# Products grouped by width behind waits of their own, and GpSimd's Newton steps moved between two remainders

## The chip, the cores and the metric

The kernel runs on 1 core of one Trainium2 chip. The metric is device time in microseconds (us), the median of several executions. Engines are named as the profile names them: PE is TensorE (PEld its weight loads), DVE is VectorE, ACT is ScalarE, POOL is GpSimd, SP is SyncE, whose queue issues most of the transfers.

## The reference

Two layers over 4096 nodes with 256 features. All matrices are fp32.

```python
def _L0_gnn_ref(x, adj, W, b):
    agg = jnp.matmul(adj, x)
    out = jnp.matmul(agg, W.T) + b
    return jax.nn.relu(out)
...
    q = x @ Wq.T + bq
    k = x @ Wk.T + bk
    v = x @ Wv.T + bv
    scale = 1.0 / jnp.sqrt(jnp.asarray(q.shape[-1], q.dtype))
    a = q @ k.T * scale + spatial_encoding + edge_encoding
    attn = jax.nn.softmax(a, axis=-1)
    return attn @ v
...
    x = _layernorm(x + _L0_gnn_ref(x, adj, ...), axis=-1)
    x = _layernorm(x + _L1_gnn_ref(x, adj, adj, ...), axis=-1)
```

## The kernel before, in words

**Precision.** Every product of two fp32 matrices is made from parts: a rounded part ("hi") and the remainder ("lo", the whole minus hi). ScalarE writes the rounded parts, VectorE and GpSimd subtract to get the remainders. Left hi meets right hi and right lo at once, because the two right parts lie side by side: a matmul of 512 columns. Left lo meets right hi: a matmul of 256 columns into the upper half of the same bank. So each 128 x 128 block of the left operand costs one matmul of 512 and one of 256 columns, called a pair here.

**Layer 1.** `adj` comes in 32 row tiles of 4 chunks; a chunk holds 8 blocks. ScalarE rounds a chunk, VectorE takes its remainder (`a_ready`), and `aggregate` on TensorE runs its 8 pairs. After each row tile VectorE adds the bias and x, and takes the norm's statistics; GpSimd turns the variance into `rstd` by three Newton steps of four tiny operations each (`newton_a`, `rstd`) from VectorE's first guess (`guess`), and scales the tile (`normed`).

**Between the layers** x1 is transposed and z (the query side of the scores, folded into one product) and v are projected, 512-column matmuls for z, 256-column ones for v.

**Layer 2.** A step handles one of 32 row tiles t. `score` gives four chunks of 1024 scores each (12 matmuls of 512 columns). VectorE adds `adj` and finds the maximum (L936), and from four chunks the bias of the exponential, `exp_bias` (L951). ScalarE exponentiates (L746), SyncE deals each chunk out to another layout (`dealt`, four transfers of a chunk, L364), VectorE transposes it (`transpose_p`, L958, into `pT`). Each chunk then splits into two pieces: ScalarE rounds both (L753, `pT_hi`), GpSimd takes the remainder of the even piece (`pT_lo` on GpSimd, L1174), VectorE that of the odd piece (`pT_lo` on VectorE, L806). `attend` on TensorE multiplies a piece of 4 blocks, 4 pairs; it lags the scores by part of a step. `pT` is a single buffer, so a transpose also waits for both remainders of the chunk before it (`chunk_ready`). When a row tile's products are done, VectorE scales by the sum, adds the residual, takes the statistics and the guess (L802), and GpSimd's `finish` makes the Newton steps (from L1106 to L1114), scales the tile (L1119) and stores it to `out` (L1168).

**Order.** Every engine's list is written by hand, loops included; there is no scheduler. VectorE's `step` has transposes 0 to 3 of tile t, the remainders between them, the four additions of `adj` for tile t+1, and the residual and statistics of tile t-1 after transpose 1. GpSimd's list is remainders and `finish` of tile t-1, in the order that the change moves.

## Time and profile before

| | |
|---|---|
| median of 3 runs | 1208.03 us (1207.43 to 1208.35) |
| the profiled execution | 1209.78 us, its span 1208.1 us |
| mean granted TensorE clock | 0.992 of full speed |
| busy in the span | TensorE 97%, its weight loads 83%, VectorE 67%, ScalarE 41%, GpSimd 50% |
| layer 1 | about 36 to 393 us |
| layer 2 | from about 449 us on |

Busy is the time in which an engine had an instruction in flight. Matmuls overlap their neighbours, so TensorE's share says only that something was always in flight; how fast it streams is read from how many matmuls start in a stretch. A time in a row is measured from the start of the span.

### The profile page before, as it was taken

The page shows a single profiled execution, that of the slowest core. Times are in us where ns is not written, and L with a number is a line of the kernel's source. Part 1 is how long each engine was busy: PE and PEld are TensorE (multiplying, and loading weights), DVE is VectorE, ACT ScalarE, POOL GpSimd, SP SyncE. Part 2 cuts the span into 40 slices and gives each one's busy share as a digit, 9 for nine tenths or more (in the row PEclk, how much of TensorE's full clock was granted, in tenths as well). Part 3 has the DMA queues.
Part 4 walks back from the last instruction along what each step waited for, and adds up shares of the span by engine and source line. Part 5 has one row for each costly group of instructions (what it writes and reads, how often), then busy time and mean ns, then how long its engine had stood idle before and what let it go on. Part 6 is the DMA issues. An engine that isn't in the chain of part 4 may idle for free.

```text
span 1208.1 us, 22226 instructions
## 1 busy us (share of the span) xinstructions
PE 1172.8 (97%) x6266; PEld 999.5 (83%) x6266; DVE 810.7 (67%) x1384; ACT 496.5 (41%) x741; POOL 600.5 (50%) x1086
## 2 busy tenths in 40 slices
PE   7999999999999998999999999999999999999985
PEld 7888888888888876888888888888888888888864
DVE  6766556656655885767667767767767767767764
ACT  6533433433332762443443343343343343343341
POOL 0277777777778520343444444444444444443443
PEclk9999999999999999999999999999999999999997
DMA  8666676676664688799899899789898789888872
GB/s 263 217 218 222 231 226 216 222 234 213 223 231 150 174 236 213 199 215 208 189 210 213 192 216 206 200 219 205 201 214 217 194 213 211 200 211 210 205 168 50
DMA packets 153000, 249.33 MB, mean 206 GB/s; under 512 B 16560, under 2 KB 111536, under 8 KB 152976
## 3 DMA queue, kind: packets, MB, share of 16 engines
q1 hardware_dynamic: 148416, 236.58, 75.2%
q0 software_dynamic: 4560, 12.46, 3.2%
q8 instruction: 12, 0.20, 0.1%
q14 instruction: 12, 0.10, 0.0%
HBM read 160.89 MB, written 20.97 MB: 151 GB/s over the span
## 4 chain that ended last, share of the span: by engine, by line
PE 55%; DVE 1%; issue 1%; POOL 1%; DMA 0%; ACT 0%; SPq 0%; ACTq 0%; DVEq 0%; POOLq 0%
PE o_bank L581 18%; PE o_bank L583 9%; PE s_pair L410 9%; PE s_pair L412 9%; PE s_pair L411 9%; DVE pT_split L806 0%; DMA dealt<-scores 0%; POOL pT_split L1174 0%; PE t_bank L569 0%; ACT pT_split L753 0%; DVE pT L958 0%; DVE scores L936 0%; SPq L364 0%; POOL normed L1119 0%; DVE pT_last L958 0%
## 5 line engine op out<-in xcount | busy, mean ns | idle before, releaser
L581 PE MATMUL o_bank<-rhs_split,pT_split 128*128 128x512 f32 x1024 | 366.4, 396 | 10.7 <-DVE pT_split L806 6.4
L1174 POOL TENSOR_TENSOR pT_split<-pT,pT_split 128x512 fp32r<-128x512 f32 x126 | 163.2, 1295 | 375.9 <-ACT pT_split L753 375.1
L473 PE MATMUL o_bank<-rhs_split,a_split 128*128 128x512 f32 x1024 | 321.7, 395 | 0.0
L583 PE MATMUL o_bank<-rhs_split,pT_split 128*128 128x256 f32 x1024 | 288.4, 282 | 0.0
L753 ACT ACTIVATE pT_split<-pT 128x512 fp32r<-128x512 f32 x252 | 145.4, 624 | 328.0 <-DVE pT L958 323.7
L581 PEld LDWEIGHTS o_bank<-rhs_split,pT_split 128*128 128x128 f32 x1024 | 193.5, 189 | 58.8 <-POOL pT_split L1174 12.7
L476 PEld LDWEIGHTS o_bank<-rhs_split,a_split 128*128 128x128 f32 x1024 | 192.4, 188 | 45.5
L679 ACT ACTIVATE a_split<-a_raw 128x1024 fp32r<-128x1024 f32 x128 | 135.5, 1061 | 207.8 <-DMA a_raw<-in_adjT 161.9
L806 DVE TENSOR_TENSOR pT_split<-pT,pT_split 128x512 fp32r<-128x512 f32 x126 | 128.8, 1022 | 118.9 <-ACT pT_split L753 118.9
L410 PE MATMUL s_pair<-x1T_split,z_tile 128*128 128x512 f32 x512 | 206.8, 404 | 1.7 <-DVE row_max_of L936 1.0
L958 DVE STREAM_TRANSPOSE pT<-dealt 128x1024 f32<-128x1024 f32 x126 | 156.5, 1242 | 74.3 <-DMA dealt<-scores 69.4
L412 PE MATMUL s_pair<-x1T_split,z_tile 128*128 128x512 f32 x512 | 204.2, 399 | 0.0
L411 PE MATMUL s_pair<-x1T_split,z_tile 128*128 128x512 f32 x512 | 203.9, 398 | 0.0
L476 PE MATMUL o_bank<-rhs_split,a_split 128*128 128x256 f32 x1024 | 201.2, 278 | 0.0
L583 PEld LDWEIGHTS o_bank<-rhs_split,pT_split 128*128 128x128 f32 x1024 | 195.3, 191 | 5.0
L746 ACT ACTIVATE scores<-scores,exp_bias 128x1024 f32<-128x1024 f32 x128 | 145.8, 1141 | 110.4 <-DVE exp_bias L951 110.4
L936 DVE CUSTOM_DVE_ANT_0 scores<-s_pair,adj_ring 128x1024 f32<-128x1024 f32 x128 | 155.5, 1215 | 10.9 <-DMA adj_ring<-in_adj 7.7
L473 PEld LDWEIGHTS o_bank<-rhs_split,a_split 128*128 128x128 f32 x1024 | 155.9, 189 | 0.0
L806 DVE TENSOR_TENSOR a_split<-a_raw,a_split 128x1024 fp32r<-128x1024 f32 x128 | 148.5, 1220 | 1.5 <-ACT a_split L679 1.4
L410 PEld LDWEIGHTS s_pair<-x1T_split,z_tile 128*128 128x128 f32 x512 | 96.2, 188 | 24.7 <-DVE row_max_of L936 1.3
L412 PEld LDWEIGHTS s_pair<-x1T_split,z_tile 128*128 128x128 f32 x512 | 96.2, 188 | 24.6
L411 PEld LDWEIGHTS s_pair<-x1T_split,z_tile 128*128 128x128 f32 x512 | 96.5, 189 | 18.9
(111 smaller groups left out, 1081.2 us busy)
## 6 DMA issues: line engine op xcount, KB each, us to landing
a_raw<-in_adjT SPq DMA_DIRECT2D x128, 512.0 KB, 6.0
adj_ring<-in_adj SPq DMA_DIRECT2D x128, 512.0 KB, 5.3
dealt<-scores SPq DMA_DIRECT2D x512, 128.0 KB, 4.1
z_scratch<-z_stage SPq DMA_DIRECT2D x32, 256.0 KB, 3.2
z_tile<-z_scratch SPq DMA_DIRECT2D x32, 256.0 KB, 4.1
x_raw<-in_xT SPq DMA_DIRECT2D x8, 512.0 KB, 4.3
resid<-in_x SPq DMA_DIRECT2D x32, 128.0 KB, 2.3
x_scratch<-normed POOLq DMA_DIRECT2D x32, 128.0 KB, 2.3
```

Source lines behind the costliest of these rows:

```text
L410: pe.matmul(bank, left(HI), right(HI), start=first, stop=False)
L411: pe.matmul(bank, left(HI), right(LO), start=False, stop=False)
L412: return pe.matmul(bank, left(LO), right(HI), start=False, stop=last)
L473: pe.matmul(o_bank[slot][:, :], a_split[:, slot, c, HI, cols], rhs_split[:, jt, :, :], start=(jt == 0), stop=False)
L476: done = pe.matmul(o_bank[slot][:, D:2 * D], a_split[:, slot, c, LO, cols], rhs_split[:, jt, HI, :], start=False, stop=(jt == TILES - 1))
L581: pe.matmul(o_bank[slot][:, :], pT_split[:, piece % 4, HI, k, :], rhs_split[:, jt, :, :], start=(jt == 0), stop=False)
L583: done = pe.matmul(o_bank[slot][:, D:2 * D], pT_split[:, piece % 4, LO, k, :], rhs_split[:, jt, HI, :], start=False, stop=(jt == TILES - 1))
L746: act.activation(s, s, ACT.Exp, bias=exp_bias[:, slot, :], scale=2.0, accum_out=row_sum_of[:, slot, c:c + 1]).then_inc(p_ready, 1)
L806: return dve.tensor_tensor(out, whole, hi.bitcast(F32), ALU.subtract)
L936: dve.tensor_tensor_reduce(out=scores[:, slot, c * SCW:(c + 1) * SCW], in0=s_pair[c % 2].rearrange("p b n -> p (b n)"), in1=adj_ring[:, c ...
L958: dve.transpose(turned[:, :, :].rearrange("p w (q i) -> p q w i", q=QUADS), dealt[:, c % DR].rearrange("p q (w i) -> p q w i", i=S)).then_ ...
L1174: pool.tensor_tensor(pT_split[:, PP * c % 4, LO], turned[:, 0:GT], pT_split[:, PP * c % 4, HI].bitcast(F32), ALU.subtract).then_inc(pT_lo_ ...
```

## The change

Three edits. (1) `aggregate`: of each chunk the 8 matmuls of 512 columns come first, then the 8 of 256; before, they alternated two by two. (2) `attend`: of each piece the 4 matmuls of 512 columns come first, behind a wait for the rounded part alone, then the 4 of 256 columns behind a wait for that piece's remainder (GpSimd's for the even piece, VectorE's for the odd one). Before, they alternated one by one, behind one wait per chunk for both remainders. (3) GpSimd: the Newton steps of `finish` become a function of their own and run between the remainders of chunks 1 and 2; scaling and store follow the remainder of chunk 2. Before, Newton steps, scaling and store all came between the remainders of chunks 2 and 3. For the last tile and in layer 1 the order on GpSimd stays.

```diff
--- before.py
+++ after.py
@@ -464,17 +464,13 @@
                     if first:
                         pe.wait_ge(y_ready, 2 * GROUPS * (c + 1) // AC)
                     pe.wait_ge(a_ready, AC * t + c + 1)
-                    for j in range(0, JA, 2):
-                        for part in (HI, LO):
-                            for jj in (j, j + 1):
-                                jt = c * JA + jj
-                                cols = slice(jj * P, (jj + 1) * P)
-                                if part == HI:
-                                    pe.matmul(o_bank[slot][:, :], a_split[:, slot, c, HI, cols],
-                                              rhs_split[:, jt, :, :], start=(jt == 0), stop=False)
-                                else:
-                                    done = pe.matmul(o_bank[slot][:, D:2 * D], a_split[:, slot, c, LO, cols],
-                                                     rhs_split[:, jt, HI, :], start=False, stop=(jt == TILES - 1))
+                    for j in range(JA):
+                        pe.matmul(o_bank[slot][:, :], a_split[:, slot, c, HI, j * P:(j + 1) * P],
+                                  rhs_split[:, c * JA + j, :, :], start=(c == 0 and j == 0), stop=False)
+                    for j in range(JA):
+                        done = pe.matmul(o_bank[slot][:, D:2 * D], a_split[:, slot, c, LO, j * P:(j + 1) * P],
+                                         rhs_split[:, c * JA + j, HI, :], start=False,
+                                         stop=(c == AC - 1 and j == JA - 1))
                     done.then_inc(a_used, 1)
 
             aggregate(0, 0, False, first=True)
@@ -574,14 +570,16 @@
                 t = 2 * i + slot
                 if c == 0:
                     need(pe, o_read, t - 1)
-                chunk_ready(pe, t, c)
                 for piece in range(PP * c, PP * (c + 1)):
+                    need(pe, pT_hi, HC * t + piece + 1)
                     for k in range(GT):
-                        jt = piece * GT + k
-                        pe.matmul(o_bank[slot][:, :], pT_split[:, piece % 4, HI, k, :], rhs_split[:, jt, :, :],
-                                  start=(jt == 0), stop=False)
+                        pe.matmul(o_bank[slot][:, :], pT_split[:, piece % 4, HI, k, :],
+                                  rhs_split[:, piece * GT + k, :, :], start=(piece == 0 and k == 0), stop=False)
+                    need(pe, pT_lo_dve if piece % PP else pT_lo_pool, SC * t + c + 1)
+                    for k in range(GT):
                         done = pe.matmul(o_bank[slot][:, D:2 * D], pT_split[:, piece % 4, LO, k, :],
-                                         rhs_split[:, jt, HI, :], start=False, stop=(jt == TILES - 1))
+                                         rhs_split[:, piece * GT + k, HI, :], start=False,
+                                         stop=(piece == HC - 1 and k == GT - 1))
                     done.then_inc(pv_done, 1)
 
             pe.wait_ge(zv_ready, 4 * (GROUPS - 1))
@@ -1096,7 +1094,7 @@
         def _(pool):
             pool.wait_ge(const_loaded, 80)
 
-            def normalise(n, slot):
+            def newton(n, slot):
 
 
                 hold(pool, "gpsimd", ln_seed, n + 1)
@@ -1115,6 +1113,8 @@
                     r = rstd[:, :]
                     if k < NEWTON_STEPS - 1:
                         pool.wait_ge(ln_newton, before + 4)
+
+            def scale_rows(n, slot):
                 hold(pool, "gpsimd", ln_newton, 4 * NEWTON_STEPS * (n + 1))
                 pool.tensor_scalar(normed[:, slot, :], acc[:, slot, :], mean_var[:, slot, 0:1], rstd[:, :],
                                    ALU.subtract, ALU.mult).then_inc(ln_done, 1)
@@ -1124,7 +1124,8 @@
                 if again:
                     pool.wait_ge(x1_stored[slot], 16 * i)
                     pool.wait_ge(x1b_stored[slot], 16 * i)
-                normalise(t, slot)
+                newton(t, slot)
+                scale_rows(t, slot)
                 pool.wait_ge(ln_done, t + 1)
                 pool.tensor_tensor(x1b[:, slot, :], normed[:, slot, :], bv_all[:, :], ALU.add).then_inc(x1b_ready, 1)
                 pool.dma_start(x1_dram[t], normed[:, slot, :]).then_inc(x1_stored[slot], 16)
@@ -1163,7 +1164,7 @@
                 t = 2 * i + slot
                 if again:
                     pool.wait_ge(out_stored[slot], 16 * i)
-                normalise(TILES + t, slot)
+                scale_rows(TILES + t, slot)
                 hold(pool, "gpsimd", ln_done, TILES + t + 1)
                 pool.dma_start(out[t], normed[:, slot, :]).then_inc(out_stored[slot], 16)
 
@@ -1174,33 +1175,26 @@
                 pool.tensor_tensor(pT_split[:, PP * c % 4, LO], turned[:, 0:GT],
                                    pT_split[:, PP * c % 4, HI].bitcast(F32), ALU.subtract).then_inc(pT_lo_pool, 1)
 
-            def pieces(t):
-                for c in range(SC - 1):
-                    pT_lo(t, c)
-
-            pieces(0)
-            pT_lo(0, 3)
-            pieces(1)
-            finish(0, 0, False)
-            pT_lo(1, 3)
-            pieces(2)
-            finish(0, 1, False)
-            pT_lo(2, 3)
-            pieces(3)
-            finish(1, 0, True)
-            pT_lo(3, 3)
+            def turn(t, i, slot, again):
+                pT_lo(t, 0)
+                pT_lo(t, 1)
+                newton(TILES + 2 * i + slot, slot)
+                pT_lo(t, 2)
+                finish(i, slot, again)
+                pT_lo(t, 3)
+
+            for c in range(SC):
+                pT_lo(0, c)
+            turn(1, 0, 0, False)
+            turn(2, 0, 1, False)
+            turn(3, 1, 0, True)
             with pool.Fori(2, TILES // 2 - 1) as i:
-                pieces(2 * i)
-                finish(i - 1, 1, True)
-                pT_lo(2 * i, 3)
-                pieces(2 * i + 1)
-                finish(i, 0, True)
-                pT_lo(2 * i + 1, 3)
-            pieces(TILES - 2)
-            finish(TILES // 2 - 2, 1, True)
-            pT_lo(TILES - 2, 3)
+                turn(2 * i, i - 1, 1, True)
+                turn(2 * i + 1, i, 0, True)
+            turn(TILES - 2, TILES // 2 - 2, 1, True)
             for c in range(SC):
                 pT_lo(TILES - 1, c, pT_last[c % 2])
+            newton(2 * TILES - 2, 0)
             finish(TILES // 2 - 1, 0, True)
             pool.wait_ge(out_stored[0], 16 * TILES // 2)
             pool.wait_ge(out_stored[1], 16 * (TILES // 2 - 1))
```

TensorE in a layer-1 chunk, before; the rows are one whole chunk behind its wait:

```order
L473 MATMUL o_bank<-rhs_split,a_split 128x512 [waits a_ready]
L473 MATMUL o_bank<-rhs_split,a_split 128x512
L476 MATMUL o_bank<-rhs_split,a_split 128x256 x2
L473 MATMUL o_bank<-rhs_split,a_split 128x512 x2
L476 MATMUL o_bank<-rhs_split,a_split 128x256 x2
L473 MATMUL o_bank<-rhs_split,a_split 128x512 x2
L476 MATMUL o_bank<-rhs_split,a_split 128x256 x2
L473 MATMUL o_bank<-rhs_split,a_split 128x512 x2
L476 MATMUL o_bank<-rhs_split,a_split 128x256 x2
```

and now two chunks:

```order
L468 MATMUL o_bank<-rhs_split,a_split 128x512 [waits a_ready]
L468 MATMUL o_bank<-rhs_split,a_split 128x512 x7
L471 MATMUL o_bank<-rhs_split,a_split 128x256 x8
L468 MATMUL o_bank<-rhs_split,a_split 128x512 [waits a_ready]
L468 MATMUL o_bank<-rhs_split,a_split 128x512 x7
L471 MATMUL o_bank<-rhs_split,a_split 128x256 x8
```

The same 16 matmuls stand behind the same wait, in two runs.

TensorE in a layer-2 chunk, before, the first 12 of its 16 matmuls:

```order
L581 MATMUL o_bank<-rhs_split,pT_split 128x512 [waits pT_lo_dve,pT_lo_pool]
L583 MATMUL o_bank<-rhs_split,pT_split 128x256
L581 MATMUL o_bank<-rhs_split,pT_split 128x512
L583 MATMUL o_bank<-rhs_split,pT_split 128x256
L581 MATMUL o_bank<-rhs_split,pT_split 128x512
L583 MATMUL o_bank<-rhs_split,pT_split 128x256
L581 MATMUL o_bank<-rhs_split,pT_split 128x512
L583 MATMUL o_bank<-rhs_split,pT_split 128x256
L581 MATMUL o_bank<-rhs_split,pT_split 128x512
L583 MATMUL o_bank<-rhs_split,pT_split 128x256
L581 MATMUL o_bank<-rhs_split,pT_split 128x512
L583 MATMUL o_bank<-rhs_split,pT_split 128x256
```

and now the whole chunk, both pieces:

```order
L576 MATMUL o_bank<-rhs_split,pT_split 128x512 [waits pT_hi]
L576 MATMUL o_bank<-rhs_split,pT_split 128x512 x3
L247 REGISTER_ALU
L580 MATMUL o_bank<-rhs_split,pT_split 128x256 [waits pT_lo_pool]
L580 MATMUL o_bank<-rhs_split,pT_split 128x256 x3
L247 REGISTER_ALU
L576 MATMUL o_bank<-rhs_split,pT_split 128x512 [waits pT_hi]
L576 MATMUL o_bank<-rhs_split,pT_split 128x512 x3
L580 MATMUL o_bank<-rhs_split,pT_split 128x256 [waits pT_lo_dve]
L580 MATMUL o_bank<-rhs_split,pT_split 128x256 x3
```

One place with two waits became four places with one wait each; the first is for the rounded part only.

GpSimd in the loop of layer 2, one tile, before. `pT_split` rows are the remainders of chunks 0 to 3, `newton_a` and `rstd` the Newton steps (12 rows, of which the first and the last stand here), `normed` the scaling; rows that only compute an address are left out:

```order
L1174 TENSOR_TENSOR pT_split<-pT,pT_split 128x512 [waits pT_hi]
L1174 TENSOR_TENSOR pT_split<-pT,pT_split 128x512 [waits pT_hi]
L1174 TENSOR_TENSOR pT_split<-pT,pT_split 128x512 [waits pT_hi]
L1106 TENSOR_TENSOR newton_a<-guess 128x1 [waits ln_seed]
...
L1114 TENSOR_TENSOR rstd<-rstd,newton_a 128x1 [waits ln_newton]
L1119 TENSOR_SCALAR normed<-acc,mean_var,rstd 128x256 [waits ln_newton]
L1168 DMA out<-normed 128x256
L1174 TENSOR_TENSOR pT_split<-pT,pT_split 128x512 [waits pT_hi]
```

and now:

```order
L1175 TENSOR_TENSOR pT_split<-pT,pT_split 128x512 [waits pT_hi]
L1175 TENSOR_TENSOR pT_split<-pT,pT_split 128x512 [waits pT_hi]
L1104 TENSOR_TENSOR newton_a<-guess 128x1 [waits ln_seed]
...
L1112 TENSOR_TENSOR rstd<-rstd,newton_a 128x1 [waits ln_newton]
L1175 TENSOR_TENSOR pT_split<-pT,pT_split 128x512 [waits pT_hi]
L1119 TENSOR_SCALAR normed<-acc,mean_var,rstd 128x256 [waits ln_newton]
L1169 DMA out<-normed 128x256
L1175 TENSOR_TENSOR pT_split<-pT,pT_split 128x512 [waits pT_hi]
```

The Newton steps moved ahead of the third remainder, scaling and store stayed between the third and the fourth.

Step t in what follows is the stretch that begins with transpose 0 of tile t.

## Rows read from the trace of the kernel before

**Rows 1.** The page, busy time of the engines: us (share of span) x instructions.

```profile
PE 1172.8 (97%) x6266; PEld 999.5 (83%) x6266; DVE 810.7 (67%) x1384; ACT 496.5 (41%) x741; POOL 600.5 (50%) x1086
```

**Rows 2.** The waits of TensorE over the whole span: us, times, longest.

```profile
PE o_bank L581 <- DVE pT_split L806: 6.4, 4, 3.9
```

**Rows 3.** Two stretches, TensorE alone: busy (x matmuls), clock, DMA share, GB/s.

```profile
14.00:29.00 15.00, 15.00 (x128) 1.00 0.92 308
100.00:300.00 200.00, 200.00 (x1151) 1.00 0.68 223
```

**Rows 4.** TensorE in order of time, projection of z: start, us.

```profile
424.14 0.40 PE L410 MATMUL s_pair<-x1T_split,w_split 128*128 128x512 f32 x1
...
426.22 0.92 PE L501 MATMUL t_bank<-ident,x_group 128*128 128x128 f32 x7
```

**Rows 5.** The waits of VectorE, 490 to 1150 us: us, times, longest.

```profile
DVE pT L958 <- DMA dealt<-scores: 64.9, 29, 3.1
...
DVE scores L936 <- PE s_pair L412: 0.5, 2, 0.3
```

**Rows 6.** All engines in order of time, one step: start, us [idle before <-releaser].

```profile
890.73 0.15 DVE L802 TENSOR_SCALAR guess<-half_bits 128x1 int32<-128x1 int32 x1
...
890.82 0.69 DVE L806 TENSOR_TENSOR pT_split<-pT,pT_split 128x512 fp32r<-128x512 f32 x1
...
893.93 1.16 ACT L753 ACTIVATE pT_split<-pT 128x512 fp32r<-128x512 f32 x2 [4.03 <-DVE pT L958]
...
894.64 1.29 POOL L1174 TENSOR_TENSOR pT_split<-pT,pT_split 128x512 fp32r<-128x512 f32 x1 [3.89 <-ACT pT_split L753]
...
895.12 1.36 DVE L806 TENSOR_TENSOR pT_split<-pT,pT_split 128x512 fp32r<-128x512 f32 x1 [1.30 <-ACT pT_split L753]
...
895.88 0.64 POOL L1106 TENSOR_TENSOR newton_a<-guess 128x1 f32<-128x1 f32 x1
...
898.13 0.16 DVE L951 TENSOR_TENSOR exp_bias<-c_all,row_max 128x1 f32<-128x1 f32 x1
...
899.66 2.50 SPq L364 DMA_DIRECT2D dealt<-scores  x4
...
899.68 0.19 POOL L1114 TENSOR_TENSOR rstd<-rstd,newton_a 128x1 f32<-128x1 f32 x1
...
901.25 0.40 PE L410 MATMUL s_pair<-x1T_split,z_tile 128*128 128x512 f32 x1
...
902.06 0.63 POOL L1168 DMA_DIRECT2D out<-normed  x1 [0.75 <-POOL normed L1119]
...
902.73 1.31 POOL L1174 TENSOR_TENSOR pT_split<-pT,pT_split 128x512 fp32r<-128x512 f32 x1
...
904.09 0.49 PE L581 MATMUL o_bank<-rhs_split,pT_split 128*128 128x512 f32 x1
...
905.10 1.25 DVE L958 STREAM_TRANSPOSE pT<-dealt 128x1024 f32<-128x1024 f32 x1 [2.12 <-DMA dealt<-scores]
```

**Rows 7.** VectorE, the transposes that open steps 1, 10 and 29.

```profile
493.61 1.25 DVE L958 STREAM_TRANSPOSE pT<-dealt 128x1024 f32<-128x1024 f32 x1 [1.79 <-DMA dealt<-scores]
...
700.67 1.25 DVE L958 STREAM_TRANSPOSE pT<-dealt 128x1024 f32<-128x1024 f32 x1 [2.41 <-DMA dealt<-scores]
...
1132.33 1.25 DVE L958 STREAM_TRANSPOSE pT<-dealt 128x1024 f32<-128x1024 f32 x1 [2.28 <-DMA dealt<-scores]
```

**Rows 8.** DMA queues, 903.4 to 905.1 us: packets, MB, share of 16 engines.

```profile
q0 software_dynamic: 47, 0.13, 27.5%
```

**Rows 9.** VectorE and GpSimd at the end, in order of time.

```profile
1190.53 1.30 POOL L1174 TENSOR_TENSOR pT_split<-pT_last,pT_split 128x512 fp32r<-128x512 f32 x1 [2.69 <-ACT pT_split L753]
...
1191.01 1.37 DVE L806 TENSOR_TENSOR pT_split<-pT_last,pT_split 128x512 fp32r<-128x512 f32 x1 [0.97 <-ACT pT_split L753]
...
1195.98 1.22 POOL L1119 TENSOR_SCALAR normed<-acc,mean_var,rstd 128x256 f32<-128x256 f32 x1 [0.22 <-POOL rstd L1114]
...
1198.24 0.15 DVE L1080 TENSOR_SCALAR half_var<-var_eps 128x1 f32<-128x1 f32 x1
```

## Prediction, made before the changed kernel ran

> **What bounds the kernel now.** I read the waits first, then counts of matmuls in stretches, then one step of the second layer in order of time. TensorE has a matmul in flight for 97% of the span [rows 1]. Its longest single wait on a second-layer product is the 3.9 us before the second chunk of the first row tile, and all four such waits on VectorE's remainders come to 6.4 us [rows 2]. The reader could conclude that TensorE alone sets the time. The first layer bears that out. In 200 us there are 1151 matmuls, one per 0.174 us, at the full granted clock of 1.00 (the higher of its two levels, 2.4 GHz), so a pair of 512 and 256 columns takes 0.348 us [rows 3].
>
> The second layer is different. In 660 us of it VectorE waited for TensorE 2 times, 0.5 us in total, but 29 times for the landing of `dealt`, 64.9 us [rows 5]. One step in order of time shows the loop that this closes [rows 6]: VectorE's `exp_bias` (starts 898.13), ScalarE's first exp, SyncE's four stores into `dealt` (from 899.66), the landing, VectorE's transpose (905.10), its further work in a fixed order, and the next `exp_bias`. The transposes that open a step start at 493.61, 700.67 and 1132.33 [rows 7]: 9 steps of 23.0 us, then 19 of 22.72 us. At 904.09 TensorE begins chunk 3 just after GpSimd's remainder of it ended (902.73 + 1.31 = 904.04) [rows 6]. So in the later steps two chains are tied: TensorE's products, with almost no slack, and this VectorE/DMA loop, which does not wait for TensorE at all. Anything that lengthens the loop lengthens the kernel; TensorE being early does not shorten it.
>
> **Layer 1: the new order of products.** No instruction is added; 1024 pairs change order, from 2 and 2 to 8 and 8. The trace shows two long runs of one width. In the projection of y, 256 after 256, 128 matmuls are counted in 15 us, about two of which began before the stretch: 15/126 = 0.119 us each [rows 3]. In the projection of z, 512 after 512, nine starts lie between 424.14 and 426.22: 0.231 us each [rows 4]. A chunk is now 16 x 0.174 = 2.784 us; with the run rates it is 8 x 0.231 + 8 x 0.119 = 2.800 us. That is +0.016 us x 128 chunks = +2.1 us. Bounds: the scores stream 12 matmuls of 512 columns in 904.09 - 901.25 = 2.84 us, 0.237 each [rows 6], and with that a chunk costs +0.064, +8.2 us in all; if order means nothing, 0. I take +2.1, because the moving rows here lie together as in the projection of z. The cover to name is none: TensorE has no idle time in this stretch.
>
> The Trainium skill, page "TensorE: Matmul & The Clock Gate", section "Back-to-back issue gap", gives an isolated gap of N/2.4 + 2.5 ns whatever stands before it, some 216 and 109 ns; by that rule, an estimate, the reorder would cost 0 and not 2.1 us.
>
> **Layer 2: the waits of TensorE.** Before, a chunk of 16 products waited for both remainders; now four products need only the rounded part, the next four GpSimd's remainder, and so on. TensorE gets more slack: chunk 3 need no longer wait for the remainder that ended at 904.04. That a met wait costs nothing shows in the first layer, where each chunk has one and the mean stays 0.174 us [rows 3]. The 3.9 us stall near the front shrinks, by about the 1.8 us that lie between GpSimd's start (894.64, the rounding done) and the end of VectorE's remainder (895.12 + 1.36) of one chunk [rows 6]. But the next `exp_bias` and `dealt` do not follow from these products, so I book nothing for it: TensorE just arrives earlier and waits later. Behind each waiting matmul stand the next scores, for which VectorE waited 0.5 us in all [rows 5].
>
> **Layer 2: GpSimd's Newton steps.** They need VectorE's seed (`guess`, ends 890.73 + 0.15 = 890.88) and stood after the remainder of chunk 2. Now they stand before it. Their first instruction cannot start in earnest before VectorE's subtraction (890.82 + 0.69 = 891.51) has ended, as at 895.88, where it took 0.64 until VectorE's ended at 896.48 [rows 6]. From there the twelve took until 899.68 + 0.19 = 899.87, which is 3.39 us. So they end at 891.51 + 3.39 = 894.90. The remainder of chunk 2, which started at 894.64 once its rounded part was ready (the first of ScalarE's two, 893.93 and some 0.6), starts at 894.92 instead: +0.28. What stands behind it? VectorE's own remainder of the same chunk, issued at 895.12, took 1.36 and not 0.69: it ended 0.55 after GpSimd's (894.64 + 1.29 = 895.93). It is thus blocked while GpSimd's subtraction runs, and moves by the same +0.28, with `exp_bias`, the exp, the stores and the next transpose behind it. This is on the loop: 29 steps x 0.28 = +8.1 us if nothing is given back.
>
> What may give back: the store of `out`. It is issued at 902.06, and in the 1.7 us before the transpose the software queue takes 27.5% of the 16 engines [rows 8], 0.47 us, just when the last `dealt` is landing. Now scaling and store come straight after chunk 2: scaling from 896.2 (1.2 us and perhaps 0.5 blocked), the issue 0.75 later, 898.6, some 3.4 us earlier, ahead of the four stores. The gain lies between 0 and 0.47 us per step; I take 0.20, less than half, since the last `dealt` also has its own latency (from the last issue, 902.16, to 905.08). Net +0.08 x 29 = +2.3 us, with bounds 29 x (0.28 - 0.47) = -5.5 and +8.1. GpSimd's last remainder of the tile, done near 902 instead of 904.04, gains 2 us of slack and the loop nothing, for the transpose waits for `dealt`. VectorE's last remainder (0.69 now) will meet it and take some 1.3; VectorE idles 2.1 us ahead of the transpose [rows 6], which hides it.
>
> **The end.** The last chunk's products started when VectorE's remainder was done, 1191.01 + 1.37 = 1192.38, and took 8 x 0.348 = 2.8. Now the first four can start when GpSimd's remainder does (1190.53), its remainder ends 1191.83, and the rest follows: 1190.53 + 0.93 = 1191.46, wait to 1191.83, + 0.47 + 0.93 + 0.47 = 1193.7 against 1195.2, 1.5 us earlier. VectorE's last Newton steps wait for GpSimd's scaling of the tile before, which ends at 1195.98 + 1.22 = 1197.20, and start now at 1198.24 [rows 9]. So at most 1.0 us is gained: -1.0.
>
> **Sum.** The profiled execution took 1209.8 us (span 1208.1), the median of the runs is 1208.0, 1.8 lower. +2.1 + 2.3 - 1.0 = +3.4: 1213.2 against 1209.8, or 1211.5 against the median. A change under 0.2% (2.4 us) cannot be told from none here.
>
> **Rivals.**
> *GpSimd's detour does not reach the loop and the layer 2 loop gets shorter (faster).* The give-back is nearer 0.40 than 0.20, or VectorE's subtraction of chunk 2 (issued 895.12) gets in before GpSimd's, since only 0.2 us separate them, and then takes 0.69. For it: the first nine steps were 0.3 us longer than the later ones [rows 7], so the landing does vary with what shares the time. Price: 29 x (0.28 - 0.40) = -3.5, with +0 to +2.1 and -1.0: about -3.5, 1204.5. It decides from a give-back above 0.28. The Trainium skill, "SBUF — State Buffer", section "Who interferes with whom", says of a VectorE instruction with two SBUF inputs that whichever engine issues first takes the shared pair for the whole instruction; by it the order of those two starts turns the sign of this term, and the 1.36 against 0.69 above agrees with it.
> *It all but cancels (within 0.2%).* The order of products costs nothing, loop and tail as in the sum or slightly better: +0.5 - 1.0, near 1208. For it: only 0.016 us per chunk separates the orders.
> *The loop takes the whole 0.28 (much slower).* The earlier `out` store delays the first `dealt` as much as it frees the last; with 512-column runs at 0.237: +8.1 + 2.1 to 8.2 - 1.0, 1217 to 1223. Against it: both need the far end of a bound.
>
> **Chances.** The sum above 0.42, the faster rival 0.22, cancelling 0.20, much slower 0.16. The range that leaves about 2 in 10 out is 1204 to 1219; the likeliest case alone spans 1210 to 1214.5. Within 0.2% takes the cancelling case and an edge of the sum: 0.30. Faster 0.24, slower 0.46.
>
> **What would show it.** Right: first-layer chunks near 2.80 us; GpSimd's chunk-2 remainder starting 0.25 to 0.3 later after the seed than now and VectorE's with it; the time from seed to `exp_bias` 7.5 us instead of 7.25; the last issue to the last landing of `dealt` near 2.7 instead of 2.9; no wait of TensorE on a remainder in the steady steps. Wrong: if VectorE's chunk-2 subtraction takes 0.69, if the steps come out under 22.72 us, or if 256-column runs keep to 0.115.

## The result, and the profile after

The changed kernel takes 1213.59 us (median of 6 runs, 1212.09 to 1215.13), the kernel before 1207.53 us (6 runs in all, 1205.58 to 1208.35). The ratio is 1.0055, 95% interval 1.0042 to 1.0068: slower by 0.55%, and above the 0.2% that can be told from no change. The profiled execution took 1215.0 us, its span 1213.3 us at a mean granted clock of 0.992, against a span of 1208.1 before: +5.2 us.

The page hardly tells where they went. This is its first line of the changed kernel (us, share of the span, instructions):

```profile
PE 1179.1 (97%) x6266; PEld 1004.4 (83%) x6266; DVE 837.1 (69%) x1384; ACT 496.2 (41%) x741; POOL 605.5 (50%) x1086
```

As many instructions on each engine as in [rows 1]; VectorE is busy 26 us longer, because some of its subtractions take longer. The opening transposes of the steps say more. These are those of steps 1, 10 and 29, the same three as in [rows 7]:

```profile
492.34 1.25 DVE L956 STREAM_TRANSPOSE pT<-dealt 128x1024 f32<-128x1024 f32 x1 [0.18 <-DMA dealt<-scores]
...
699.19 1.25 DVE L956 STREAM_TRANSPOSE pT<-dealt 128x1024 f32<-128x1024 f32 x1 [1.84 <-DMA dealt<-scores]
...
1137.59 1.25 DVE L956 STREAM_TRANSPOSE pT<-dealt 128x1024 f32<-128x1024 f32 x1 [1.57 <-DMA dealt<-scores]
```

Step 1 opens 1.27 us earlier than before (493.61), step 29 opens 5.26 us later (1132.33). So 28 steps gave 6.53 us, 0.233 each: (1137.59 - 492.34)/28 = 23.04 us against (1132.33 - 493.61)/28 = 22.81. The rest of the +5.2: -1.3 up to step 1, -0.5 over steps 29 and 30, +0.5 from the last opening transpose to the end (both taken up below).

**One step after, in order of time** (start, us, what; in brackets the idle time before and what ended it), the same step as in [rows 6]; it opens at 883.42:

```profile
889.73 1.15 ACT L751 ACTIVATE pT_split<-pT 128x512 fp32r<-128x512 f32 x2 [3.80 <-DVE pT L956]
...
891.71 0.15 DVE L800 TENSOR_SCALAR guess<-half_bits 128x1 int32<-128x1 int32 x1
891.81 0.69 DVE L804 TENSOR_TENSOR pT_split<-pT,pT_split 128x512 fp32r<-128x512 f32 x1
892.04 0.51 POOL L1104 TENSOR_TENSOR newton_a<-guess 128x1 f32<-128x1 f32 x1 [0.32 <-DVE guess L800]
...
894.91 1.16 ACT L751 ACTIVATE pT_split<-pT 128x512 fp32r<-128x512 f32 x2 [4.03 <-DVE pT L956]
...
895.69 0.19 POOL L1112 TENSOR_TENSOR rstd<-rstd,newton_a 128x1 f32<-128x1 f32 x1
895.83 1.28 POOL L1175 TENSOR_TENSOR pT_split<-pT,pT_split 128x512 fp32r<-128x512 f32 x1
896.10 1.56 DVE L804 TENSOR_TENSOR pT_split<-pT,pT_split 128x512 fp32r<-128x512 f32 x1 [1.30 <-ACT pT_split L751]
...
899.32 0.16 DVE L949 TENSOR_TENSOR exp_bias<-c_all,row_max 128x1 f32<-128x1 f32 x1
...
899.50 0.63 POOL L1169 DMA_DIRECT2D out<-normed  x1 [0.74 <-POOL normed L1119]
...
900.85 2.50 SPq L364 DMA_DIRECT2D dealt<-scores  x4
...
903.62 0.37 SPq L373 DMA_DIRECT2D z_tile<-z_scratch  x1
```

The reader is to see the Newton steps fill GpSimd from 892.04 to 895.88. Its remainder of chunk 2 starts 4.12 us after the seed (895.83 - 891.71) instead of 3.91 (894.64 - 890.73), and VectorE's own remainder, though issued no later (4.39 after the seed both times), takes 1.56 instead of 1.36 us. `exp_bias` starts 7.61 instead of 7.40 us after the seed.

Over the whole second layer VectorE waits less for the landing, since its remainder of chunk 3 now meets GpSimd's and takes 1.37 us instead of 0.69, within that wait; a wait for TensorE's scores is no longer among the answer's rows. From 490 to 1150 us, total, times, longest, beside [rows 5]:

```profile
DVE pT L956 <- DMA dealt<-scores: 46.2, 29, 2.1
```

The waits of TensorE on a part of `pT_split` over the whole span were 6.4 us on VectorE's remainders [rows 2] and one of 4.3 us on GpSimd's, which ends at 1177.5; now they are 6.9 us in all. First that one before, then after:

```profile
PE o_bank L581 <- POOL pT_split L1174: 4.3, 1, 4.3
```

```profile
PE o_bank L576 <- ACT pT_split L751: 5.0, 3, 3.1
...
PE o_bank L580 <- POOL pT_split L1175: 1.9, 3, 1.1
```

**The products.** TensorE in the first layer, two chunks in a row (as against the mixed pairs in [rows 3]):

```profile
100.07 2.00 PE L468 MATMUL o_bank<-rhs_split,a_split 128*128 128x512 f32 x8
101.91 1.12 PE L471 MATMUL o_bank<-rhs_split,a_split 128*128 128x256 f32 x8
102.86 2.00 PE L468 MATMUL o_bank<-rhs_split,a_split 128*128 128x512 f32 x8
104.70 1.12 PE L471 MATMUL o_bank<-rhs_split,a_split 128*128 128x256 f32 x8
```

A chunk takes 2.79 us (102.86 - 100.07). In the second layer TensorE's own step, from one tile's first score product to the next, is to be read where it waits for nothing; first before, then after:

```profile
816.30 0.48 PE L410 MATMUL s_pair<-x1T_split,z_tile 128*128 128x512 f32 x1
...
838.95 0.48 PE L410 MATMUL s_pair<-x1T_split,z_tile 128*128 128x512 f32 x1
```

```profile
702.58 0.48 PE L410 MATMUL s_pair<-x1T_split,z_tile 128*128 128x512 f32 x1
...
725.36 0.48 PE L410 MATMUL s_pair<-x1T_split,z_tile 128*128 128x512 f32 x1
```

That is 22.65 us before and 22.78 after. The new order costs TensorE 0.13 us a step (0.004 us for each of its 32 pairs), covered by the loop, which takes 23.04 us.

### The profile page after: what moved, and what is told of

Its sections match the earlier page's. It is cut to its first block and busy times, and to the rows that moved or that the text cites. A ratio compares the mean times of both kernels' runs of the same rounds, so it can differ in the third digit from the quotient of the medians.

```text
span 1213.3 us, 22325 instructions
## 1 busy us (share of the span) xinstructions
PE 1179.1 (97%) x6266; PEld 1004.4 (83%) x6266; DVE 837.1 (69%) x1384; ACT 496.2 (41%) x741; POOL 605.5 (50%) x1086
## 5 line engine op out<-in xcount | busy, mean ns | idle before, releaser
L576 PE MATMUL o_bank<-rhs_split,pT_split 128*128 128x512 f32 x1024 | 282.2, 397 | 5.0 <-ACT pT_split L751 5.0
L468 PE MATMUL o_bank<-rhs_split,a_split 128*128 128x512 f32 x1024 | 256.6, 392 | 0.0
L804 DVE TENSOR_TENSOR pT_split<-pT,pT_split 128x512 fp32r<-128x512 f32 x126 | 155.8, 1237 | 118.8 <-ACT pT_split L751 118.8
L576 PEld LDWEIGHTS o_bank<-rhs_split,pT_split 128*128 128x128 f32 x1024 | 185.0, 191 | 40.4 <-ACT pT_split L751 4.1
L468 PEld LDWEIGHTS o_bank<-rhs_split,a_split 128*128 128x128 f32 x1024 | 184.1, 189 | 32.9
L580 PEld LDWEIGHTS o_bank<-rhs_split,pT_split 128*128 128x128 f32 x1024 | 157.6, 190 | 28.1 <-POOL pT_split L1175 6.3
L580 PE MATMUL o_bank<-rhs_split,pT_split 128*128 128x256 f32 x1024 | 165.3, 283 | 2.4 <-POOL pT_split L1175 1.9
L471 PEld LDWEIGHTS o_bank<-rhs_split,a_split 128*128 128x128 f32 x1024 | 139.7, 190 | 10.0
L471 PE MATMUL o_bank<-rhs_split,a_split 128*128 128x256 f32 x1024 | 142.8, 282 | 0.0
```

Of the source, the lines that this page charges most:

```text
L468: pe.matmul(o_bank[slot][:, :], a_split[:, slot, c, HI, j * P:(j + 1) * P], rhs_split[:, c * JA + j, :, :], start=(c == 0 and j == 0), sto ...
L471: done = pe.matmul(o_bank[slot][:, D:2 * D], a_split[:, slot, c, LO, j * P:(j + 1) * P], rhs_split[:, c * JA + j, HI, :], start=False, sto ...
L576: pe.matmul(o_bank[slot][:, :], pT_split[:, piece % 4, HI, k, :], rhs_split[:, piece * GT + k, :, :], start=(piece == 0 and k == 0), stop= ...
L580: done = pe.matmul(o_bank[slot][:, D:2 * D], pT_split[:, piece % 4, LO, k, :], rhs_split[:, piece * GT + k, HI, :], start=False, stop=(pie ...
L804: return dve.tensor_tensor(out, whole, hi.bitcast(F32), ALU.subtract)
```

## The experiments

Twelve kernels ran, each in five rounds against the kernel before. Two theories stood at first. **L**: the loop takes on what the early Newton steps add, through VectorE's blocked subtraction. **P**: the order of the products costs the time on TensorE. For all of them, means over steps 1 to 28, worked out from each trace, in us from the step's opening transpose; "landing" is from the start of the last issue of `dealt` of chunk 0 to its landing, "TensorE" its own step where it waits for nothing. TensorE enters the steps with a lead, so the loop's step can be longer than TensorE's until the lead is used up, or shorter while the loop catches up:

| kernel | exp_bias | landing | step | TensorE | ratio to before (95%) |
|---|---|---|---|---|---|
| before | 15.73 | 3.64 | 22.81 | 22.65 | 1 |
| changed | 15.91 | 3.68 | 23.04 | 22.78 | 1.0055 (1.0042 to 1.0068) |
| products only | 15.71 | 3.58 | 22.74 | 22.78 | 1.0012 (1.0003 to 1.0021) |
| GpSimd only | 15.92 | 3.67 | 23.04 | 22.65 | 1.0068 (1.0054 to 1.0081) |
| aggregation only | 15.75 | 3.58 | 22.78 | 22.65 | 1.0012 (1.0003 to 1.0021) |
| Newton after chunk 2 | 15.71 | 3.71 | 22.87 | 22.78 | 1.0015 (1.0007 to 1.0024) |
| VectorE first | 15.42 | 3.87 | 22.75 | 22.78 | 1.0016 (1.0007 to 1.0025) |
| store later | 15.92 | 3.54 | 22.91 | 22.78 | 1.0048 (1.0034 to 1.0062) |
| before, VectorE first | 15.64 | 3.47 | 22.69 | 22.65 | 1.0015 (1.0006 to 1.0024) |
| by piece, VectorE first | 15.55 | 3.61 | 22.61 | 22.65 | 0.9984 (0.9975 to 0.9993) |
| changed, z_tile later | 15.91 | 3.83 | 23.19 | 22.78 | 1.0087 (1.0073 to 1.0102) |
| by piece, plain | 15.77 | 3.67 | 22.89 | 22.65 | 1.0021 (1.0012 to 1.0030) |
| by piece, VectorE first, z_tile later | 15.24 | 3.94 | 22.63 | 22.65 | 0.9974 (0.9962 to 0.9985) |
| before, thin store | 15.70 | 3.74 | 22.88 | 22.65 | 1.0030 (1.0017 to 1.0043) |

The landing of one profile is not exact: it is 3.58 in the two kernels that change only TensorE, beside 3.64, and 3.71 and 3.54 in the two variants of the changed kernel that issue `out` at about 22 us of the step. A difference of 0.17 us is 4.8 us over 28 steps. The profile of the kernel before is itself a high one: 1209.8 us, where 29 and 27 runs of it beside the kernels of this table had medians of 1206.34 and 1204.75. So the ratios, from runs on one chip, decide on differences of a few us, and the traces tell where.

### Products only, GpSimd only, aggregation only

The first has only TensorE's edits (aggregation and `attend`), the second only GpSimd's, the third only the aggregation of the first layer:

```diff
 # GpSimd only
-    pieces(t); finish(...); pT_lo(t, 3)
+    pT_lo(t, 0); pT_lo(t, 1); newton(...); pT_lo(t, 2); finish(...); pT_lo(t, 3)
```

> The two edits of TensorE alone (products by width in both layers, waits per piece); GpSimd as before. Theory L (the loop: in layer 2 the changed kernel is longer because VectorE's exp_bias comes 0.19 us later per step, behind GpSimd's chunk-2 remainder): that is gone here, steps go back to 22.8 us, the front is 1.3 us earlier as in the changed kernel, the first layer costs under 1 us; total 0 to -2 us against before (ratio 0.998 to 1.000). Rival P (the order of the products costs it: TensorE's own step grew from 22.65 to 22.78 us): +3 to +6 us, ratio 1.003 to 1.005.

> The GpSimd edit alone; TensorE's order and waits as before. Theory L: exp_bias 0.19 us later after the opening transpose in each step, steps of about 23.0 us instead of 22.8, total +5 to +7 us, ratio 1.004 to 1.006. Rival P: no change or slightly faster, since TensorE no longer waits for GpSimd's chunk-3 remainder: 0 to -1.5 us.

> The first layer's order of products alone. The trace of the changed kernel shows a chunk of 2.793 us against 2.787, +0.9 us over 128 chunks, and the second layer opening at the same time. Theory L: 0 to +1 us. The prediction's term was +2.1 us; rival P wants at least +2.

Measured: 1208.10, 1214.96 and 1207.34 us, beside 1206.34 of the kernel before in the same runs. GpSimd's edit alone has the whole slowdown (1.0068, its interval overlaps the changed kernel's), and nearly the whole lengthening of the step (+0.226 of +0.233). In that kernel VectorE's blocked subtraction reads as in the changed one (VectorE in order of time; 1.57 us), and its waits from 490 to 1150 us no longer have one for TensorE:

```profile
897.20 1.57 DVE L806 TENSOR_TENSOR pT_split<-pT,pT_split 128x512 fp32r<-128x512 f32 x1 [1.30 <-ACT pT_split L753]
```

```profile
DVE pT L958 <- DMA dealt<-scores: 47.4, 29, 2.5
```

P falls as the cause of the slowdown: all of TensorE's edits together cost 0.12%, and so does the first layer's part alone.

### Newton after chunk 2

The changed kernel, except that the twelve instructions stand behind the remainder of chunk 2 and the scaling and the store behind chunk 3:

```diff
-    newton(...)
     pT_lo(t, 2)
-    finish(i, slot, again)
+    newton(...)
     pT_lo(t, 3)
+    finish(i, slot, again)
```

> The changed kernel with GpSimd's order turned once more: remainder of chunk 2, Newton steps, remainder of chunk 3, then scaling and store. Theory L: the chunk-2 remainder is back at 12.2 us after the opening transpose, exp_bias at 15.73, steps 22.8 us or less, TensorE no longer waits for chunk 3; total -1 to -3 us against before (0.9975 to 0.999). If instead the store of out decides (it is issued here near 21.5 us of the step, after the last dealt), the last landing comes 0.2 us sooner and steps fall to 22.6, -5 us. Rival P: +3 us or more, as in the changed kernel.

Measured: 1208.27 us, 1.0015 (1.0007 to 1.0024). `exp_bias` is back at 15.71 and most of the slowdown gone, which L wanted. The gain over the kernel before that I expected did not come. `out`, now issued at 21.87 us, sped up no landing (3.71), and VectorE still waits for no scores from 490 to 1150 us: the loop, at 22.87 us, sets the step. TensorE's own 22.78 us, from the new order of products, would have left at most 0.03 us under the 22.81 of before in any case.

### VectorE first, in the changed kernel and in the one before

GpSimd's remainder of chunk 2 waits for the second rounding of the chunk also, so VectorE's subtraction, which waits for that alone, is issued first. The same edit in both kernels:

```diff
-    pool.wait_ge(pT_hi, HC * t + PP * c + 1)
+    pool.wait_ge(pT_hi, HC * t + PP * c + (2 if c in (2,) and turned is pT else 1))
```

> The changed kernel, except that GpSimd's remainder of chunk 2 of each tile (but the last) also waits until ScalarE has rounded the second piece of the chunk, so that VectorE's remainder of the same chunk is issued first. Theory L (the loop of VectorE, exp, dealt and transpose takes on what GpSimd's early Newton steps add, because VectorE's chunk-2 subtraction is blocked while GpSimd's runs): VectorE's remainder takes 0.69 instead of 1.37 us and ends about 0.8 us earlier, exp_bias starts at T0+15.1 to 15.4 instead of T0+15.92 (T0: the transpose that opens the step), and GpSimd's remainder ends at T0+14.0 to 14.6, which nobody in the loop waits for. The loop falls below TensorE's own step of 22.7 to 22.8 us and TensorE sets the time: step mean 22.75 to 22.85, 1205 to 1209 us. Rival Q (the step is lengthened by where the out store and its transfers now lie, not by the blocked subtraction): exp_bias moves but the step stays near 23.0, 1212 to 1215 us. Rival N (the one that starts first does not keep the other out; both are slowed alike): VectorE's subtraction still takes 1.2 us or more and nothing changes.

> The kernel before with one more wait: GpSimd's remainder of chunk 2 also waits for the rounding of the chunk's second piece, so that VectorE's subtraction is issued first. Theory L: VectorE's subtraction takes 0.69 us, exp_bias starts at T0+15.1 to 15.3 instead of T0+15.73; the loop would allow 22.2 to 22.4 us, and the step becomes TensorE's own 22.65, so 29 steps x (22.65 - 22.81) = about -5 us: 1201 to 1206 us. GpSimd's remainders then come later (chunk 3 near T0+22), and if TensorE waits for them the gain shrinks to 0 to -2 us. Rival N: no change of any of these, 1206 to 1209 us. Rival Q: exp_bias earlier, step unchanged at 22.8, 1207 to 1209 us.

In the changed kernel with this edit, the two subtractions of one step and `exp_bias`, in order of time:

```profile
891.26 0.69 DVE L804 TENSOR_TENSOR pT_split<-pT,pT_split 128x512 fp32r<-128x512 f32 x1 [1.30 <-ACT pT_split L751]
891.30 1.80 POOL L1175 TENSOR_TENSOR pT_split<-pT,pT_split 128x512 fp32r<-128x512 f32 x1 [0.27 <-ACT pT_split L751]
...
894.44 0.16 DVE L949 TENSOR_TENSOR exp_bias<-c_all,row_max 128x1 f32<-128x1 f32 x1
```

VectorE was 0.04 us ahead and took 0.69 us; GpSimd took 1.80 instead of 1.28 and ended 1.15 us after VectorE (893.10 - 891.95). With GpSimd ahead it was VectorE that took 1.56. Over steps 1 to 28 it is the same: VectorE starts 0.05 us ahead and the two take 0.69 and 1.80 us; in the changed kernel GpSimd starts 0.26 ahead and they take 1.57 and 1.29. So the one that starts first runs at its own speed and the other is held up until it is nearly done, and in these kernels a lead of 0.04 us decided it. The Trainium skill, page "SBUF — State Buffer", section "Who interferes with whom", has a VectorE instruction with two SBUF inputs contend with GpSimd's reads, and issue order decide who blocks; by this the trace agrees, at 0.69 and 1.80 against 1.56 and 1.28 us.

The time followed as L said: 1207.04 us, 1.0016 (1.0007 to 1.0025) instead of 1.0055, with the Newton steps still early. VectorE now waits for TensorE, 490 to 1150 us:

```profile
DVE pT L956 <- DMA dealt<-scores: 51.7, 28, 3.0
DVE scores L934 <- PE s_pair L412: 7.8, 16, 0.8
```

So the bound has moved to TensorE's own 22.78 us. Of the 0.49 us that `exp_bias` came earlier (15.42 against 15.91, those waits for scores included) the landing took back 0.19 (3.87 instead of 3.68), and the other 0.30 shortened the step, 23.04 to 22.75.

In the kernel before, the same edit gave nothing: 1206.87 beside 1204.75 us, 1.0015 (1.0006 to 1.0024), where I expected -5 us. VectorE's waits from 490 to 1150 us, and the last opening transpose, show why:

```profile
DVE pT L958 <- DMA dealt<-scores: 43.3, 24, 2.4
DVE scores L936 <- PE s_pair L412: 18.2, 41, 1.0
DVE pT L958 <- POOL pT_split L1174: 14.8, 6, 2.5
```

```profile
1173.21 1.25 DVE L958 STREAM_TRANSPOSE pT<-dealt 128x1024 f32<-128x1024 f32 x1 [4.72 <-POOL pT_split L1174]
```

The steps are at 22.69, close to TensorE's 22.65, so there was little left to win. And GpSimd, which there has Newton, scaling and store all ahead of its last remainder, was pushed 0.5 to 0.6 us later in each step: the transposes began to wait for it. In most of those 14.8 us `dealt` had not landed either; GpSimd held up the transposes of steps 25 to 30 by 0.2 to 1.0 us each, 4.0 in all, and step 31 could not open before 1173.21, while its `dealt` had landed at 1170.02, 3.2 us earlier. How much of the missing 5 us each of the two has is not settled: the profile of the kernel before took 1209.8 us, 5 us above the median of its runs beside this kernel, so the two traces cannot be set against each other that closely, and the usual step of the kernel before may well be nearer to 22.7 than to the 22.81 of its profile.

### Store later

The changed kernel with `finish` behind the remainder of chunk 3, Newton still early:

```diff
     pT_lo(t, 2)
-    finish(i, slot, again)
     pT_lo(t, 3)
+    finish(i, slot, again)
```

> The changed kernel, except that only GpSimd's scaling and its store of out stand after the remainder of chunk 3; the twelve Newton steps stay ahead of the remainder of chunk 2. Theory L: the steps stay at 22.95 to 23.1 us, since the detour (GpSimd's and VectorE's chunk-2 remainders and exp_bias 0.19 late) is untouched; 1212 to 1216 us. Rival Q (the early store of out costs the 0.2 us per step, for instance by lying with the first dealt packets): steps fall to 22.75 to 22.85, 1206 to 1209 us, with exp_bias still at T0+15.9.

Measured: 1211.22 us, 1.0048 (1.0034 to 1.0062), not to be told from the changed kernel's 1.0055 (1.0042 to 1.0068). `exp_bias` stayed at 15.92. Moving the store of `out` by 6 us, from 16.08 to 22.09, moved the time little or not at all; the Newton steps' place did it. In its one profile the landing is 0.14 shorter (3.54) and the step 0.13 (22.91, below the range expected); the other kernel with the store so late has 3.71, and the runs' intervals overlap, so a small effect of the store is neither shown nor excluded.

### What shares the landing: z_tile later, and a thin store

The prediction had counted on `out` leaving the last 1.7 us before the transpose. It left. But this is that stretch in the changed kernel (905.0 to 906.7 us; packets, MB, share of 16 engines):

```profile
q1 hardware_dynamic: 371, 0.44, 104.6%
```

And in the kernel before (903.4 to 905.1 us), where [rows 8] had the other queue's 27.5%:

```profile
q1 hardware_dynamic: 251, 0.36, 76.6%
```

76.6 + 27.5 = 104.1% before, 104.6% after (a packet counts whole where it starts, so the sum can pass 100): what `out` left was taken by SyncE's queue, which carries the awaited `dealt` and, issued right behind it, `z_tile`, `resid` and the next `dealt`. The sizes say which: in that queue the packets from 512 B to 2 KB, as `dealt` and `resid` have them, rose from 111 to 224 in the stretch, and those of 2 KB, as `z_tile` has them, fell from 118 to 104. So it was mostly `dealt` or `resid` and not `z_tile`; how much of it was the awaited `dealt` these rows do not separate. Two kernels tested whether the share matters. One moves `z_tile`'s load behind the stores of chunk 1:

```diff
     deal(t, slot, 0)
-    if ahead >= 2:
-        sp.wait_ge(s_product, SC * (t + 1))
-        sp.dma_start(z_tile[:, slot]..., z_dram[t + 2])...
     if again:
         sp.wait_ge(o_read, t - 1)
         sp.dma_start(resid[:, slot], x1b_dram[t])...
     deal(t, slot, 1)
+    if ahead >= 2:
+        sp.wait_ge(s_product, SC * (t + 1))
+        sp.dma_start(z_tile[:, slot]..., z_dram[t + 2])...
```

> The changed kernel, except that SyncE's load of z_tile, which it issues some 0.9 us behind the last of the four stores into dealt of chunk 0, stands behind the stores of chunk 1. The theory of the missing give-back (with out gone from the last 1.7 us before the transpose, the packets of z_tile take that time, so the last dealt lands no sooner): the last issue to the last landing falls from 3.68 us by 0.1 to 0.5, the step from 23.05 to between 22.78 (TensorE's own) and 22.9, and the time to 1205 to 1210 us. Rival V (the landing's latency does not depend on what shares the 16 engines there): 3.6 to 3.7 us, step 23.0 to 23.05, 1211 to 1214 us.

Measured: 1216.74 us, 1.0087 (1.0073 to 1.0102), slower still, where I expected it faster. SyncE's issues around the landing of one step:

```profile
904.96 2.49 SPq L364 DMA_DIRECT2D dealt<-scores  x4
907.64 0.45 SPq L373 DMA_DIRECT2D resid<-x_bv_scratch  x1
908.29 2.48 SPq L364 DMA_DIRECT2D dealt<-scores  x4
```

Nothing was cleared: `resid` and the next `dealt` moved up by one place each. In the changed kernel the next `dealt` began 3.85 us after the first of these four (904.70 - 900.85), here 3.33 (908.29 - 904.96). The landing grew from 3.68 to 3.83, the step by the same 0.15 to 23.19. My test was badly made for its question, but it fits the loop from its other end: 0.15 us of landing over 28 steps are 4.2 us, and the ratio rose by 0.0032, 3.9 us.

The other leaves out most of the store of `out` in the kernel before: 8 of 128 rows are written, 120 rows of every tile but the last are left out.

```diff
-    pool.dma_start(out[t], normed[:, slot, :])
+    pool.dma_start(out[t][0:8], normed[0:8, slot, :])
```

> The kernel before, but each store of out by GpSimd writes only 8 of the 128 rows (120 rows of every tile but the last are left out), at the same place in the program. It measures by itself what the store of out, issued at T0+19.6, costs the last dealt. If the prediction's give-back was real (0.2 us per step, at most 0.47), the last issue to the last landing falls from 3.64 to 3.44 or below (3.17 at the least), the steps from 22.81 to TensorE's own 22.65, and the time by 3 to 5 us, to 1201 to 1203 us. If the packets of out cost the last dealt nothing, because z_tile, resid and the next dealt fill what they leave, the landing stays at 3.55 to 3.7 us and the time within 2 us of the kernel before.

Measured: 1210.51 us, 1.0030 (1.0017 to 1.0043); landing 3.74. The last 1.7 us before one transpose (902.16 to 903.86 us):

```profile
q1 hardware_dynamic: 339, 0.44, 97.1%
q0 software_dynamic: 18, 0.00, 1.2%
```

The store is gone from the stretch and the other queue is at 97.1% instead of 76.6. The landing is no earlier, where 3.44 or less was expected, and the time no shorter. This speaks against the give-back of 0.2 us a step directly: taking the store out of its old place gained nothing. Why this kernel is even 0.3% slower is open; its landings are 0.1 us later, and nothing that ran shows what makes them so.

### By piece, with the products in turn

The candidates for a faster kernel keep the order of products of before (512 and 256 in turn), take from the change a wait for each piece, and have the Newton steps between the remainders of chunks 2 and 3, the scaling and the store behind chunk 3. The second of the three also has VectorE first, at chunks 0 and 2:

```diff
-    chunk_ready(pe, t, c)
     for piece in range(PP * c, PP * (c + 1)):
+        need(pe, pT_lo_dve if piece % PP else pT_lo_pool, SC * t + c + 1)
```

> The fastest kernel so far (products in turn, a wait for each piece, GpSimd's Newton steps between the remainders of chunks 2 and 3 and its scaling and store after chunk 3) without the extra wait that puts VectorE's subtraction first. Theory A (the gain of that kernel comes from the shorter way from transpose to exp_bias, vector first): exp_bias back at T0+15.7, steps 22.75 to 22.85, 1205 to 1207 us, level with before. Rival B (it comes from the waits by piece at the front and at the end, and from TensorE's shorter step with products in turn): steps at 22.7, 1202 to 1204 us.

> Products in the order before (512 and 256 in turn), with a wait for each piece (GpSimd's remainder for the first piece of a chunk, VectorE's for the second); GpSimd's Newton steps between the remainders of chunks 2 and 3, its scaling and store after chunk 3; and VectorE's subtraction issued first at chunks 0 and 2. Theory L: exp_bias at T0+15.0 to 15.3, no waits of TensorE on a remainder in the steady steps, step = TensorE's own 22.65 to 22.7: 1200 to 1204 us, the fastest of all. Rival (TensorE waits for GpSimd's chunk-0 or chunk-2 remainder, which now comes 0.7 us later): waits appear on the first piece of those chunks, 1206 to 1210 us. Rival (the loop is bound by the landing of dealt, not by exp_bias): exp_bias earlier, last landing not, step 22.8, 1207 us.

> The fastest kernel so far with SyncE's load of z_tile behind the stores of chunk 1. If TensorE's own step of 22.65 us is all that bounds its second layer, nothing is gained in the steady steps: 1201 to 1204 us. If the spread of the landings (steps of 21.6 to 23.8 us) still held it up now and then, it gains up to 2 us: 1199 to 1201 us. If the later z_tile load makes the next scores wait, TensorE shows waits for it and the time is over 1205 us.

Plain: 1209.35 us beside 1205.96, 1.0021 (1.0012 to 1.0030), `exp_bias` at 15.77. With VectorE first: 1202.70 us beside 1204.75, 0.9984 (0.9975 to 0.9993); with `z_tile` later too: 1202.55 beside 1205.96, 0.9974 (0.9962 to 0.9985). The two are faster than both kernels. Their intervals overlap; that `z_tile`'s place adds anything is not shown. VectorE first is what made the difference (1.0021 to 0.9984), and unlike in the kernel before no transpose waited for GpSimd. VectorE's waits, 490 to 1150 us, and TensorE's over the whole span, of the kernel with 0.9984:

```profile
DVE pT L958 <- DMA dealt<-scores: 50.0, 42, 2.6
DVE scores L936 <- PE s_pair L412: 22.3, 27, 1.2
```

```profile
PE o_bank L581 <- POOL pT_split L1177: 6.8, 5, 2.0
```

VectorE waits for TensorE 27 times, and TensorE's own step is 22.65 us from the fourth tile to the last: here TensorE sets the pace, and the loop (22.61, catching up) has slack.

## Why the prediction was right, and where it was not

**The direction, the time and their cause held.** 1211.5 us had been predicted, 1213.6 came. The step on which it turned, that GpSimd's Newton steps push the two remainders of chunk 2 and with them the loop, is shown by the GpSimd edit alone (1.0068), by its undoing (1.0015) and by putting VectorE first (1.0016). The starting point was read with one slip: the longest wait of TensorE on a second-layer product was not the 3.9 us near the front but the 4.3 us on GpSimd's remainder at 1177.5, shown above; no term of the sum used it. That all of TensorE's edits together come to 1.0012 fits the forecast too: the loop covers them.

**The detour: 0.28 predicted, 0.19 measured.** The working put the end of the twelve instructions 4.17 us after the seed, and they end there (895.88 - 891.71 = 4.17). GpSimd's remainder, however, starts at 895.83, 0.05 before the record of the last of them ends, and mean for mean it is 0.20 late, `exp_bias` 0.19. 29 x 0.19 = 5.5 us, where 8.1 had been booked.

**The give-back: 0.20 predicted, none measured.** This is the step that failed. Freed time was counted as time for the last `dealt`, since `out` held 27.5% of the engines just then. But the stretch stayed at 104.6% of them. The last landing came no sooner (3.64 before, 3.68 after), and leaving out nearly all of the store did not bring it forward either (3.74). The prediction looked at who leaves and not at who stands behind in SyncE's order. Net, a step became 0.233 us longer instead of 0.08: 6.5 us over 28 steps instead of 2.3.

**Layer 1: +2.1 predicted, about 0.8 measured.** By the starts of its matmuls, the median chunk takes 2.787 us before and 2.793 after: +0.8 us in 128 chunks. Step 0 even opens at the same time in both traces (471.75 and 471.66). The run rates that were taken, 0.231 and 0.119 us, are right by the rows (2.00 us of eight and 1.12 of eight begin 1.84 and 0.95 apart), and 1.84 + 0.95 is 2.79. The +0.016 was a difference of two rounded rates, smaller than what they could carry. The Trainium skill, page "TensorE: Matmul & The Clock Gate", section "Back-to-back issue gap", has the isolated gap, that of a single matmul, depend on the width alone; carried over to this stream the order would cost 0, and the rows, within 0.01 us a chunk, are nearer to that than to the sum. The measured 0.230 us for 512 columns is above its 216 ns.

**The front: booked at nothing, gave 1.2 us.** The prediction took the shorter stall ahead of the second chunk for something that TensorE would wait for elsewhere. From opening transpose 0 to 1 the kernel took 21.86 us before (471.75 to 493.61) and 20.68 after. Here the shorter stall did reach the transpose. With TensorE's edits alone it is 21.12 us, with GpSimd's alone 21.71. By which way is open. One thing the prediction had no term for is TensorE's clock. In both traces it was granted 0.50, the lower of its two levels (1.2 GHz), for a stretch about this stall, and there the next matmul starts 0.43 us behind one of 512 columns instead of 0.23. Before, TensorE had been idle 3.92 us until 482.86; after, it was idle for 3.12 us until 480.65. First before, then after (busy, clock, DMA share, GB/s):

```profile
483.10:486.40 3.30, 3.30 (x11) 0.50 1.04 234
```

```profile
479.60:486.30 6.70, 5.65 (x17) 0.50 0.73 176
```

So the lower clock does not explain the gain: the kernel with the shorter step 0 has the longer such stretch.

**The end: -1.0 predicted, about 0 measured.** The transposes of step 31 open at 1177.47 before and 1182.19 after, 4.7 us apart and not 5.3: steps 29 and 30 were 0.5 us shorter in all. From there to the end it is 30.6 and 31.1 us, 0.5 longer, and so the two cancel. This last part also holds a stretch at a granted clock of 0.50: 1175.9 to 1182.7 before, in and behind the wait of 4.3 us, and 1186.1 to 1189.5 after, where TensorE had been busy 3.21 of 4.60 us. What they cost the end is not separated. The last rows, after, in order of time, beside [rows 9]:

```profile
1195.80 1.29 POOL L1175 TENSOR_TENSOR pT_split<-pT_last,pT_split 128x512 fp32r<-128x512 f32 x1 [2.69 <-ACT pT_split L751]
...
1201.21 1.22 POOL L1119 TENSOR_SCALAR normed<-acc,mean_var,rstd 128x256 f32<-128x256 f32 x1 [0.21 <-issue]
...
1202.47 0.15 DVE L1078 TENSOR_SCALAR half_var<-var_eps 128x1 f32<-128x1 f32 x1 [0.63 <-POOL normed L1119]
...
1203.04 0.61 POOL L1169 DMA_DIRECT2D out<-normed  x1 [0.61 <-POOL normed L1119]
...
1204.44 0.36 SPq L402 DMA_DIRECT2D out<-normed  x1
```

The two stores of the kernel before:

```profile
1197.82 0.62 POOL L1168 DMA_DIRECT2D out<-normed  x1 [0.61 <-POOL normed L1119]
...
1200.22 0.36 SPq L402 DMA_DIRECT2D out<-normed  x1
```

That VectorE would wait for GpSimd's scaling was right (0.63 us). But the span does not end on VectorE's last tile. From SyncE's last store to the end it is 7.9 us before and 8.9 after; from GpSimd's last store it is 10.3 in both (1208.1 - 1197.82, 1213.3 - 1203.04), and in 11 of the 12 other traces too (10.29 to 10.31). GpSimd's last store, and what GpSimd has behind it (see the last section), sets the end, and its Newton steps for that tile still stand behind its last remainder. What VectorE's last tile gains is gained by nobody.

**The signs that the prediction named.** Seed to `exp_bias`, counted from the seed's end: 7.25 before, 7.5 predicted, 899.32 - 891.86 = 7.46. VectorE's chunk-2 subtraction did not take 0.69. Last issue to last landing "near 2.7 instead of 2.9" (counted from the end of the issue) did not come: over the 28 steps it is 3.03 before and 3.07 after. "No wait of TensorE on a remainder in the steady steps" held until about step 24; from there on, with the loop 0.26 us a step slower than TensorE, its lead was used up, and three products start 0.2 to 0.3 us late behind GpSimd's remainder. The faster rival's two conditions were each tried: a bigger give-back does not exist, and the subtraction getting in first does take the cost away, but then TensorE's longer step caps the gain.

**How the sum came near all the same.** Of the +5.2 us of the span (+6.1 between the medians) 3.4 had been predicted. The steps were booked 4.2 us too low and the end 1.0 too low; layer 1 was booked 2.2 too high (by the opening of step 0), and the front's 1.2 were not booked: 3.4 + 4.2 + 1.0 - 2.2 - 1.2 = 5.2. The direction rests on the detour, right in kind and a third too large; that the number came so near is luck, because these terms cancel.

## What to carry to other kernels

Where two chains are within 1% of each other, look for which engine's instruction is within a few hundredths of a microsecond of another's on a shared path: here the order of two subtractions that start 0.04 to 0.5 us apart was worth 0.7 to 0.9 us of VectorE's subtraction and 0.3 us of the changed kernel's step, more than the 0.13 us by which reordering all products lengthened TensorE's. A transfer taken out of a busy stretch freed nothing here for the one that is waited for, as the others filled its place: add up all queues over that stretch, not the share of the one that moves. For the end of a program, find which of the last stores keeps a constant distance to the end of the span before booking anything for the others.
